# Loading the relation sums by due rounds, zeroing two tables in 24 steps, moving four dst rounds into attention and narrowing rowsg in a four-layer graph network

## The chip, the cores and the metric

The kernel runs on one core of one Trainium2 chip. The metric is the device time of one execution in microseconds (us). The kernel before took 3697.28 us in the median of three runs (3694.93 to 3700.2).

## The reference

Four graph layers work on x, 50,000 nodes of 128 floats, over 25,000 edges (src, dst, a type from 0 to 7; the edges are sorted by dst). Each layer takes the rectified layer norm of x and adds its result to x:

```python
h = relu(layernorm(x)); x = x + relu(segment_sum((h @ weight[type])[src], dst) + h @ self_loop + bias)
h = relu(layernorm(x)); x = x + attention(h)   # 4 heads: q of h[src], k and v of h[dst],
                                               # exp(clip(q.k)) / segment sum by src, times v, summed by src
h = relu(layernorm(x)); x = x + sage(h)        # two SAGE layers, mean of neighbours by dst, a layer norm behind each
h = relu(layernorm(x)); x = x + gcn(h)         # symmetric degree norm over the edges and self loops
```

## The kernel before

There are five phases in a row, one behind the other: REL (relation layer), ATT (attention), SAGE0, SAGE1 and GCN. Each has an edge part and a node part.

*Edge part.* 25,088 edges (196 tiles of 128) in 49 rounds of four tiles. POOL (GpSimd) issues, for each tile, an indirect DMA that gathers 128 rows from DRAM into `got` (L750). VectorE, ScalarE and TensorE normalise, transpose and multiply them. A product with a 0/1 matrix `eq` adds up the edges of one dst inside a tile, and POOL writes the segment sums into the DRAM table `sums` by an indirect DMA (`scatter`). In REL that happens in the same rounds, four rounds behind; in the SAGE phases and GCN the sums are first kept in SBUF (`parked`) and written after the edge rounds by `copy_parked` and `scatter_copied`. Attention adds its results into `attsums`, by src (`add_pair`, L811), four rounds behind its gathers. REL computes 8 typed products for a tile: VectorE masks the turned rows by type into `parked` (L1558), and TensorE multiplies them (L1204).

*Node part.* 98 groups of 512 nodes, a tile of 128 partitions x 4 nodes x 128 columns. SyncE (SP) alone issues the transfers. In iteration i its queue holds, in this order: `load_x(i)` (L631), `load_s(i-2)`, the sums of a group (L650), `store(i-9)` (L671; in REL, into `rows1`) and `row_stored(i-11)`, which waits until that store has landed and counts it. The lags are those of REL. `ring` is one SBUF buffer with slots: eight for x, four for sums, four for results. So `load_s(g)` in REL waits until the product of group g-4 is done (`n_y_ready`), and VectorE's `add_product(g)` (L1751), which writes a result slot, waits until store(g-4) has landed (`out_free`).

In an iteration of the REL node part VectorE runs, among others, `in_stats(i)` (L1674), `in_scales(i-1)`, `in_shifts(i-1)`, `add_product(i-4)`, `out_stats(i-5)`, `out_scales` and `out_shifts(i-6)` (L1743 is one of these). ScalarE normalises group i-1 and copies the turned group i-2; TensorE turns group i-1 (`bank<-ident,n_h`) and multiplies group i-3 (L1321, and L1324, which adds the sums).

*Zeroing.* `sums` is zeroed by SP at the start in ten DMAs, one behind the other; a scatter in REL waits by a table of rounds (`zero_due`) for the part that it writes. Then SP zeroes `attsums` and `rows1` in 49 steps (L581), each with one DMA per table (528 KB) from a tile of zeros; step r waits until REL round r has been turned (`turned`). Behind them two small DMAs write the rest. Only then does SP come to REL's node part, and before its first load it waits for all zeros and for all scatters of the 49 rounds.

*Due rounds.* Since the edges are sorted by dst, the sums of a group are complete after some round. In SAGE0, SAGE1 and GCN (`CHASED`), `load_s` reads this round from a table in SBUF (`due_i`, a register load at L648) and waits until POOL has counted so many rounds as landed (`rounds_landed`). In REL no such read is made.

*Passage to attention.* Attention needs rows by src and by dst. After the REL edge rounds POOL fetches the 196 tiles of dst rows from `rows1` into `parked` in 49 rounds (`fetch_dst`, L855, and `park_dst`), each as soon as SP has counted enough stored groups (`need_i`). Then POOL writes the mask `earlier`, for which it waits for the REL stores, and starts attention's rounds: `gather(0,1)`, `add_pair(r-4, 0)`, `gather(2,3)`, `add_pair(r-4, 1)`. DRAM rows are 132 floats wide (W: 128 and four for scalars of a row) in `rows1`, `rows2`, `rows3`, `rowsg` and the sums; `rowsg` lies between SAGE0 and SAGE1.

`run_steps` unrolls the head and tail of such a loop and runs the middle as a hardware loop with register indices.

Of the kernel before, what the change touches and what calls it, by code (L numbers as in the profile page):

```python
# [103 lines left out]
def gnn_stack_kernel(nc, x, src, dst, edge_type, w_rel, w_loop, b_loop, w_q, w_k, w_v,  # L104
# [33 lines left out]
    K = 4  # L138
# [5 lines left out]
    GOT = 4  # L144
    DEEP = 4


# [13 lines left out]
    with ctx:  # L161
# [66 lines left out]
        due_rounds = sb("due_rounds", [P, 1])  # L228
        due_f = sb("due_f", [P, len(CHASED)])
        due_i = sb("due_i", [1, len(CHASED), P], i32)  # L230
        zero_at = early(1)
# [96 lines left out]
        s_zero_tables = sem("s_zero_tables")  # L328
        s_gate = sem("s_gate")


# [4 lines left out]
        gathered_c = [Signal(sem(f"gathered_c{b}"), 16 * TPR) for b in range(GOT)]  # L336
        fetched = [Signal(sem(f"fetched{b}"), 16 * TPR) for b in range(2)]
        didx_ready = Signal(sem("didx_ready"), 1)
        dst_parked = Signal(sem("dst_parked"), 1, 2)
# [206 lines left out]
        ZERO_COUNT = ZPARTS + (1 if ZLEFT_A else 0) + (1 if ZLEFT - ZLEFT_A else 0)  # L546
        ZEROED_TABLES = 2 * (ROUNDS + 1)
        ZROUND = (PAD + 1) // (ROUNDS * P)
        assert 0 < PAD + 1 - ROUNDS * ZROUND * P <= P


        @block.sync
        def _(sp):
# [29 lines left out]

            run_steps(sp, [(zero_tables, 0)], ROUNDS, 1)
            for table in (attsums, rows1):
                sp.dma_start(table[ROUNDS * ZROUND * P:PAD + 1, :], zeros[0:PAD + 1 - ROUNDS * ZROUND * P, 0:W])\
                    .then_inc(s_zero_tables, 16)

            for phase in range(5):

                if phase == ATT:
                    sp.wait_ge(a_acc.sem, ROUNDS * 64)
                elif phase == REL:
                    sp.wait_ge(s_zero_sums, 16 * ZERO_COUNT)
                    sp.wait_ge(s_zero_tables, 16 * ZEROED_TABLES)
                    for b in range(2):
                        sp.wait_ge(scattered[b].sem, parity_first(1, b) * 16 * TPR)
                elif phase == SAGE0:
                    sp.wait_ge(s_due, 1)
# [13 lines left out]
                def load_x(g):  # L613
# [17 lines left out]
                    sp.dma_start(x_data(phase, g) if phase == REL else x_rows(phase, g), table[span(g), :].rearrange("(p k) c -> p k c", k=K))\  # L631
                        .then_inc(loaded[s].sem, 16)

                def load_s(g):
# [27 lines left out]
                def store(g):  # L662
                    s = g.mod(SLOTS)

                    sp.wait_ge(row_ready.sem, row_ready.after(g, phase * GROUPS))
                    if g.i is None and g.offset == GROUPS - 1:

                        o = (GROUPS - 2) % SLOTS
                        sp.wait_ge(stored[o].sem, 16 * (stores_before(phase, o) + (GROUPS - 2) // SLOTS + 1))
                    table = node_out[phase]  # L670
                    sp.dma_start(table[span(g), :].rearrange("(p k) c -> p k c", k=K),  # L671
                                 out_data(phase, g) if phase == GCN else out_rows(phase, g)).then_inc(stored[s].sem, 16)

# [17 lines left out]
        def _(pool):  # L691
# [35 lines left out]
            for phase in range(5):  # L727
# [74 lines left out]
                def add_pair(r, q):  # L802
# [7 lines left out]
                    for j in (2 * q, 2 * q + 1):  # L810
# [3 lines left out]
                            compute_op=ALU.add).then_inc(a_acc.sem, 16)  # L814

                if phase == ATT:

# [49 lines left out]
                if phase == REL:  # L867
# [248 lines left out]
        def _(pe):  # L1116
# [30 lines left out]
            pe.wait_ge(s_due_f, 1)  # L1147
            for n in range(len(CHASED)):
                last = nc.tensor.matmul(bank[1][0:1, n * P:(n + 1) * P], lhsT=due_f[:, n:n + 1], rhs=ident[:, :],
                                        start=True, stop=True)  # L1150
# [135 lines left out]
            def node_phase(phase):  # L1286
                mm = first(MATMUL, phase)

                def turn_rows(g):
# [7 lines left out]
                    for k in range(K):  # L1297
                        rows = x_rows(phase, g)[:, k, 0:D] if phase == SAGE1 else n_h[:, b, k, :]
                        last = nc.tensor.transpose(bank[b][:, k * P:(k + 1) * P], rows, ident[:, :])  # L1299
# [40 lines left out]
        def _(dve):  # L1340
# [76 lines left out]
            own.wait()  # L1417
            for n, phase in enumerate(CHASED):
                last = nc.vector.tensor_scalar(due_f[:, n:n + 1], due_rounds[:, :],
                                               float(rounds_landed.credit + parked_before(phase)), None, ALU.add)  # L1420
            last.then_inc(s_due_f, 1)
# [4 lines left out]
            dve.wait_ge(s_due_row, 1)  # L1426
            nc.vector.tensor_copy(due_i[0:1, :, :].rearrange("a n g -> a (n g)"), bank[1][0:1, 0:len(CHASED) * P])\
                .then_inc(s_due, 1)
# [225 lines left out]
            def node_phase(phase):  # L1654
# [139 lines left out]
                def mid_rows(g):  # L1794

                    rows = out_rows(phase, g)
                    dve.wait_ge(mid_scale.sem, mid_scale.after(g, first(MID_NORM, phase)))
                    out_free(dve, phase, g)
                    nc.vector.tensor_tensor(rows[:, :, 0:D], n_t[:, g.mod(DEEP), :, :],
                                            mid_a[:, g.mod(2), :].unsqueeze(2).to_broadcast([P, K, D]), ALU.mult)\  # L1800
                        .then_inc(row_ready.sem, 1)
# [82 lines left out]
```

## Time and profile before

| | |
|---|---|
| time, three runs | 3694.93, 3697.28, 3700.2 us |
| profiled execution, its time and its span | 3701.02 us, 3699.3 us |
| mean granted TensorE clock | 0.895 of 2.4 GHz |
| busy: TensorE (PE) / its weight loads (PEld) | 2617.9 us (71%) / 2288.0 us (62%) |
| busy: VectorE (DVE) | 2511.4 us (68%) |
| busy: ScalarE (ACT) | 1948.6 us (53%) |
| busy: GpSimd (POOL) | 2612.2 us (71%) |
| DMA | 638.73 MB, 173 GB/s in the mean |

By the timeline the REL edge part lies from about 65 to 608 us, REL's node part from 612 to 969, attention's rounds from 991 to 1655 and its nodes to 1915, SAGE0 to 2490, SAGE1 to 3115, GCN to 3695. How to read the rows further down: the timeline gives start and length in us, engine (SPq is a DMA issued by SP), line, operation, written<-read, count, and in brackets the idle time before it with what ended it. A group of instructions gives busy us and mean ns of one, then the idle us before them with the releasers.

### The profile page before, as it was taken

The numbers are of one execution on the slowest core, as the hardware profiler recorded it, in microseconds if no ns is written. First come the engines' busy times: TensorE is split into PE (matmuls) and PEld (weight loads), VectorE is DVE, ScalarE is ACT, GpSimd is POOL, SyncE is SP. The second block draws the span as 40 slices with busy tenths as digits, with TensorE's granted clock in tenths as the row PEclk, the third lists the DMA queues.
The fourth block names the chain that finished last, engine by engine and source line by source line (L and its number), as shares of the span: only waits on it lengthen the run. The fifth ranks groups of instructions, "written<-read, shape, count | busy, mean of one in ns | idle before, by whom it ended". The sixth has DMA issues, their size and how long they took to land. (4 is left out here: it accounts for less than half of the span.)

```text
span 3699.3 us, 82926 instructions
## 1 busy us (share of the span) xinstructions
PE 2617.9 (71%) x19724; PEld 2288.0 (62%) x19724; DVE 2511.4 (68%) x11513; ACT 1948.6 (53%) x5393; POOL 2612.2 (71%) x2673
## 2 busy tenths in 40 slices
PE   3899998888466666630018887767888775887888
PEld 3899997666465555530007765546776665776777
DVE  5677776889555445538864448883448887665998
ACT  1333334777454444421117777763446664776777
POOL 3677773666788888855457778767778784777876
PEclk9999999999787777765559999998999998999999
DMA  7544444888433333339972239982229997222998
GB/s 277 215 149 140 147 147 136 268 267 269 125 42 41 41 41 41 41 50 317 311 229 53 52 109 297 294 287 67 52 60 332 335 337 246 53 52 79 309 311 287
DMA packets 336597, 638.73 MB, mean 173 GB/s; under 512 B 62000, under 2 KB 90832, under 8 KB 335208
## 3 DMA queue, kind: packets, MB, share of 16 engines
q1 hardware_dynamic: 241758, 502.00, 41.0%
q0 software_dynamic: 90944, 133.85, 16.3%
q10 hardware_dynamic: 3786, 1.65, 0.2%
q8 instruction: 41, 0.67, 0.1%
q14 instruction: 68, 0.56, 0.0%
HBM read 371.35 MB, written 277.50 MB: 175 GB/s over the span
## 5 line engine op out<-in xcount | busy, mean ns | idle before, releaser
L750 POOL DMA_INDIRECT got<-rows,gidx x588 | 606.3, 1031 | 225.8 <-issue 173.3
L797 POOL DMA_INDIRECT sums<-got,sidx x588 | 614.9, 1046 | 168.7 <-issue 156.5
L1056 ACT ACTIVATE n_h<-ring 128x128 f32<-128x128 f32 x1176 | 482.7, 482 | 56.5 <-DVE ring L1730 45.8
L971 ACT ACTIVATE psum_out<-bank 128x132 f32<-128x132 f32 x784 | 218.8, 279 | 531.4 <-PE bank L1223 530.7
L1324 PE MATMUL bank<-ring,ident 128*128 128x128 f32 x2352 | 459.3, 277 | 0.0
L1204 PE MATMUL bank<-parked 128*128 128x128 f32 x3136 | 388.7, 278 | 11.9 <-DVE parked L1558 11.9
L1189 PE MATMUL bank<-ident,e_h 128*128 128x128 f32 x588 | 96.0, 287 | 408.0 <-ACT e_h L934 408.0
L1204 PEld LDWEIGHTS bank<-parked 128*128 128x128 f32 x3136 | 371.5, 194 | 13.7 <-issue 8.6
L811 POOL DMA_INDIRECT attsums<-ring,sidx x196 | 312.3, 1594 | 80.2 <-issue 64.5
L1324 PEld LDWEIGHTS bank<-ring,ident 128*128 128x128 f32 x2352 | 361.6, 194 | 0.0
L1461 DVE COPY gidx<-src_i 128x4 int32 (+1 forms) x227 | 45.2, 199 | 465.2 <-DMA got<-rows,gidx 204.4
L1223 PE MATMUL bank<-psum_out,eq 128*128 128x132 f32 x1568 | 351.7, 306 | 12.2 <-ACT psum_out L971 9.7
L1219 PE MATMUL bank<-msg,eq 128*128 128x132 f32 x1568 | 322.5, 287 | 24.5 <-issue 17.8
L1299 PE MATMUL bank<-ident,n_h 128*128 128x128 f32 x1176 | 200.1, 295 | 194.3 <-ACT n_h L1056 191.1
L1321 PE MATMUL bank<-w_t,n_ht 128*128 128x128 f32 x1568 | 284.6, 296 | 64.0 <-DMA ring<-sums 63.7
L1189 PEld LDWEIGHTS bank<-ident,e_h 128*128 128x128 f32 x588 | 65.5, 143 | 427.5 <-ACT e_h L934 409.7
L934 ACT ACTIVATE e_h<-got 128x128 f32<-128x128 f32 x588 | 282.5, 484 | 41.7 <-DMA got<-rows,gidx 34.2
L855 POOL DMA_INDIRECT got<-rows,didx x196 | 197.0, 1005 | 143.4 <-SPq L678 76.6
L1321 PEld LDWEIGHTS bank<-w_t,n_ht 128*128 128x128 f32 x1568 | 221.9, 198 | 117.0 <-DMA ring<-sums 90.9
L1299 PEld LDWEIGHTS bank<-ident,n_h 128*128 128x128 f32 x1176 | 129.2, 145 | 248.4 <-ACT n_h L1056 248.1
L1223 PEld LDWEIGHTS bank<-psum_out,eq 128*128 128x128 f32 x1568 | 236.1, 190 | 67.5 <-ACT psum_out L971 25.3
L1558 DVE SCALAR_TENSOR_TENSOR parked<-bank,e_ht 128x256 f32<-128x256 f32 x784 | 267.9, 417 | 9.4 <-PE bank L1159 7.8
(183 smaller groups left out, 7250.7 us busy)
## 6 DMA issues: line engine op xcount, KB each, us to landing
ring<-sums SPq DMA_DIRECT2D x392, 264.0 KB
ring<-rows SPq DMA_DIRECT2D x392, 264.0 KB, 4.7
rows<-ring SPq DMA_DIRECT2D x294, 264.0 KB
attsums<-parked SPq DMA_DIRECT2D x49, 528.0 KB
rows<-parked SPq DMA_DIRECT2D x49, 528.0 KB
ring<-attsums SPq DMA_DIRECT2D x98, 264.0 KB
rowsg<-ring SPq DMA_DIRECT2D x98, 264.0 KB
ring<-rowsg SPq DMA_DIRECT2D x98, 264.0 KB
```

Source lines behind the costliest of these rows:

```text
L750: pool.indirect_dma_start(out=got[:, b, j, 0:width], out_offset=None, in_=table[:, :], in_offset=bass.IndirectOffsetOnAxis(ap=gidx[:, b, j ...
L797: pool.indirect_dma_start(out=sums[:, :], out_offset=bass.IndirectOffsetOnAxis(ap=sidx[:, b, j:j + 1], axis=0), in_=got[:, b, j, :], in_of ...
L811: pool.indirect_dma_start(out=attsums[:, :], out_offset=bass.IndirectOffsetOnAxis(ap=sidx[:, b, j:j + 1], axis=0), in_=att_out[:, b, j, :] ...
L934: last = nc.scalar.activation(e_h[:, b, j, :], got[:, c, j, 0:D], ACT.Relu, bias=got[:, c, j, COL_C:COL_C + 1], scale=got[:, c, j, COL_A:C ...
L1056: last = nc.scalar.activation(n_h[:, b, k, :], x_data(phase, g)[:, k, :], ACT.Relu, bias=x_col(phase, g, k, COL_C), scale=x_col(phase, g, ...
L1204: last = nc.tensor.matmul(o, lhsT=e_htm[:, h, rel, at:at + P], rhs=w_rel_sb[:, rel, :], start=(rel == 0), stop=(rel == NREL - 1))
L1219: nc.tensor.matmul(o, lhsT=eq[:, b, j, 0, :], rhs=msg[:, b, j, :], start=True, stop=False)
L1223: nc.tensor.matmul(o, lhsT=eq[:, b, j, 1, :], rhs=carried, start=False, stop=True)\
L1299: last = nc.tensor.transpose(bank[b][:, k * P:(k + 1) * P], rows, ident[:, :])
L1321: last = nc.tensor.matmul(o, lhsT=n_ht[:, b, k * P:(k + 1) * P], rhs=node_w[phase], start=(bias is None), stop=(not summed and k == K - 1))
L1324: last = nc.tensor.matmul(o, lhsT=ident[:, :], rhs=s_rows(phase, g)[:, k, 0:D], start=False, stop=(bias is None or k == K - 1))
L1558: last = nc.vector.scalar_tensor_tensor(out=e_htm[:, h, rel, :], in0=type_bank[b][:, at:at + 2 * P], scalar=float(rel), in1=e_ht[:, b, at: ...
```

## The change

1. The zeroing of `attsums` and `rows1` takes 24 steps of twice the rows (two DMAs of about 1.08 MB each), paced by the turns of rounds 0 to 23; four DMAs write the rest.
2. REL's node part waits for the zeros and for the table of due rounds, no longer for all scatters. `load_s` reads a due round in REL too and waits for `rounds_landed`, which POOL now also counts in REL (`rel_landed`, six rounds behind a gather). So SP can load x and the first sums while the edge rounds still run.
3. Of the dst fetches the last four rounds (16 tiles) are made in attention's first four rounds, straight into `parked` (`late_dst`); `dst_parked`, for which ScalarE waits in every attention round, is counted two rounds later for these four. POOL sets the last tile to zero before it fetches the others.
4. `rowsg` is 128 wide: SAGE0 stores from a dense tile, SAGE1 loads x into one.

```diff
+    LATE = 4
-    rowsg = nc.dram_tensor("rowsg", (N, W), fp32, kind="Internal").ap()
+    rowsg = nc.dram_tensor("rowsg", (N, D), fp32, kind="Internal").ap()
...
-            return dense(g.mod(8)) if phase == REL else x_rows(phase, g)[:, :, 0:D]
+            return dense(g.mod(X_SLOTS.get(phase, 8))) if phase in (REL, SAGE1) else x_rows(phase, g)[:, :, 0:D]
...
-        ZROUND = (PAD + 1) // (ROUNDS * P)
+        ZSTEPS = ROUNDS // 2
+        ZROUND = (PAD + 1) // (ZSTEPS * P)
...
-            run_steps(sp, [(zero_tables, 0)], ROUNDS, 1)
+            run_steps(sp, [(zero_tables, 0)], ZSTEPS, 1)
...
                 elif phase == REL:
                     sp.wait_ge(s_zero_sums, 16 * ZERO_COUNT)
                     sp.wait_ge(s_zero_tables, 16 * ZEROED_TABLES)
-                    for b in range(2):
-                        sp.wait_ge(scattered[b].sem, parity_first(1, b) * 16 * TPR)
-                elif phase == SAGE0:
                     sp.wait_ge(s_due, 1)
...
-                    if phase in CHASED:
+                    if phase in SEG_PHASES:
 
                         gate(sp)
-                        base = rounds_landed.credit + parked_before(phase)
-                        due = sp.value_load(due_i[0:1, CHASED.index(phase), at(g)], min_val=base, max_val=base + ROUNDS)
+                        base = rounds_landed.credit + seg_index(phase) * ROUNDS
+                        due = sp.value_load(due_i[0:1, seg_index(phase), at(g)], min_val=base, max_val=base + ROUNDS)
                         sp.wait_ge(rounds_landed.sem, due)
...
+                def rel_landed(r):
+                    b = r.mod(2)
+                    pool.wait_ge(scattered[b].sem, scattered[b].after(r.div(2), parity_first(seg_index(phase), b)))
+                    pool.sem_inc(rounds_landed.sem, 1)
...
+                def late_dst(r):
+                    if r.i is None and r.offset < LATE:
+                        f = ROUNDS - LATE + r.offset
+                        for j in range(TPR):
+                            t = f * TPR + j
+                            pool.indirect_dma_start(
+                                out=parked[:, t, :], out_offset=None, in_=rows1[:, :],
+                                in_offset=bass.IndirectOffsetOnAxis(ap=dst_i[:, t:t + 1], axis=0),
+                                bounds_check=bound, oob_is_err=False).then_inc(late_fetched[r.offset].sem, 16)
+                    if r.i is None and 2 <= r.offset < LATE + 2:
+                        pool.wait_ge(late_fetched[r.offset - 2].sem, 16 * TPR)
+                        pool.sem_inc(dst_parked.sem, 1)
...
-                                     (lambda r: gather(r, range(2, 4)), 0), (lambda r: add_pair(r, 1), 4)],
+                                     (lambda r: gather(r, range(2, 4)), 0), (late_dst, 0), (lambda r: add_pair(r, 1), 4)],
...
-                    run_steps(pool, [(gather, 0), (scatter, 3 + extra(phase))], ROUNDS, 2, behind=1)
+                    run_steps(pool, [(gather, 0), (scatter, 3 + extra(phase)), (rel_landed, 5 + extra(phase))], ROUNDS, 2, behind=1)
...
-                    run_steps(pool, [(fetch_dst, 0), (park_dst, 1)], ROUNDS, 2, behind=2)
+                    nc.gpsimd.memset(parked[:, TILES - 1, :], 0.0).then_inc(s_padded, 1)
+                    pool.wait_ge(s_padded, 1)
+                    run_steps(pool, [(fetch_dst, 0), (park_dst, 1)], ROUNDS - LATE, 2, behind=2)
...
-            return dense(RING - 4 + g.mod(4)) if phase == GCN else out_rows(phase, g)[:, :, 0:D]
+            return dense(RING - 4 + g.mod(4)) if phase in (SAGE0, GCN) else out_rows(phase, g)[:, :, 0:D]
```

Two places in the order of the instructions. First SP's queue in one iteration of REL's node loop, before. `stored5`, `n_y_used`, `n_y_ready` and `row_ready` are the semaphores waited for; an ISA row is a semaphore instruction, and a REGISTER_ALU row an index computation.

```order
L617 REGISTER_ALU [waits stored5]
L631 ISA [waits n_y_used]
L631 DMA ring<-in_x_dram 128x512
L650 ISA [waits n_y_ready]
L650 DMA ring<-sums 128x528
L665 REGISTER_ALU
L671 ISA [waits row_ready]
L671 DMA rows<-ring 128x528
```

The same iteration with the change:

```order
L621 REGISTER_ALU [waits stored5]
L635 ISA [waits n_y_used]
L635 DMA ring<-in_x_dram 128x512
L652 ISA [waits n_y_ready]
L652 TENSOR_LOAD due_i
L652 ISA x2
L654 ISA [waits rounds_landed]
L654 DMA ring<-sums 128x528
L669 REGISTER_ALU
L675 ISA [waits row_ready]
L675 DMA rows<-ring 128x528
```

Between the wait for the products and the load of the sums stand now a register load, two semaphore instructions and a second wait; the store is behind them as it was behind the load. Second, POOL's queue where attention starts, before (`earlier` lies in `ring`, a row of the mask is `ring<-ring`):

```order
L818 MEMSET ring 128x512 [waits stored4,stored5,stored3,stored6,stored2,stored7,stored1,stored0]
L820 AFFINE_SELECT ring<-ring 128x512 [waits s_earlier]
L750 DMA got<-rows,gidx 128x132 [waits gidx_ready,a_h]
L750 DMA got<-rows,gidx 128x132 x3
L750 DMA got<-rows,gidx 128x132 [waits gidx_ready,a_h]
L750 DMA got<-rows,gidx 128x132 x3
```

And with the change:

```order
L840 MEMSET ring 128x512 [waits stored4,stored5,stored3,stored6,stored2,stored7,stored1,stored0]
L842 AFFINE_SELECT ring<-ring 128x512 [waits s_earlier]
L754 DMA got<-rows,gidx 128x132 [waits gidx_ready,a_h]
L754 DMA got<-rows,gidx 128x132 x3
L830 DMA parked<-rows,dst_i 128x132 x4
L754 DMA got<-rows,gidx 128x132 [waits gidx_ready,a_h]
L754 DMA got<-rows,gidx 128x132 x3
L830 DMA parked<-rows,dst_i 128x132 x4
```

Behind the four gathers of each of the first four rounds stand now the four fetches of a dst round; the mask still waits for the stores of every slot.

## Rows read from the trace of the kernel before

**Rows 1.** Timeline of one relation round.
```profile
196.26 0.33 SPq L581 DMA_DIRECT2D attsums<-parked  x1
...
200.40 1.00 POOL L750 DMA_INDIRECT got<-in_x_dram,gidx  x1 [0.30 <-issue]
...
203.09 0.17 DVE L1461 COPY gidx<-src_i 128x4 int32 x1 [2.05 <-DMA got<-in_x_dram,gidx]
...
204.47 2.73 DVE L1558 SCALAR_TENSOR_TENSOR parked<-bank,e_ht 128x256 f32<-128x256 f32 x8
...
206.90 0.33 SPq L581 DMA_DIRECT2D attsums<-parked  x1
...
207.54 1.95 PE L1204 MATMUL bank<-parked 128*128 128x128 f32 x16
```

**Rows 2.** Timeline of the relation rounds while the DMA rings were full.
```profile
111.25 0.38 SPq L581 DMA_DIRECT2D attsums<-parked  x1
...
119.61 0.99 POOL L750 DMA_INDIRECT got<-in_x_dram,gidx  x1 [0.30 <-issue]
...
126.34 0.44 SPq L581 DMA_DIRECT2D attsums<-parked  x1
...
126.95 0.41 DVE L1461 COPY gidx<-src_i 128x4 int32<-128x4 int32 x1 [8.36 <-DMA got<-in_x_dram,gidx]
...
129.33 0.46 PE L1219 MATMUL bank<-msg,eq 128*128 128x132 f32 x2 [3.16 <-issue]
...
131.09 3.68 PE L1204 MATMUL bank<-parked 128*128 128x128 f32 x16 [1.08 <-DVE parked L1558]
```

**Rows 3.** Window table: start:end, length, PE, PEld, DVE, ACT, POOL busy, clock, DMA share, GB/s.
```profile
110.00:120.00 10.00, 9.62 (x90) 9.42 (x88) 8.32 (x31) 3.91 (x11) 6.52 (x8) 1.00 0.85 322
```

**Rows 4.** Timeline of the passage from relation rounds to node part.
```profile
612.20 1.32 SPq L631 DMA_DIRECT2D ring<-in_x_dram  x3
613.57 0.43 SPq L650 DMA_DIRECT2D ring<-sums  x1
...
614.83 0.87 DVE L1674 BATCH_NORM_STATS2 in_stats<-ring 128x6 f32<-128x128 f32 x4 [6.79 <-DMA ring<-in_x_dram]
```

**Rows 5.** Groups by line, VectorE, 660 to 950 us.
```profile
L1751 DVE SCALAR_TENSOR_TENSOR ring<-bank,ring 128x512 f32<-128x512 f32 x84 | 57.3, 682 | 27.1 <-DMA rows<-ring 24.7 <-PE bank L1324 1.4
```

**Rows 6.** Waits of VectorE, 660 to 950 us: total, times, longest.
```profile
DVE ring L1751 <- DMA rows<-ring: 24.7, 37, 1.5
```

**Rows 7.** Timeline of the relation node loop.
```profile
799.71 0.35 SPq L671 DMA_DIRECT2D rows<-ring  x1
...
803.81 0.69 DVE L1751 SCALAR_TENSOR_TENSOR ring<-bank,ring 128x512 f32<-128x512 f32 x1 [0.87 <-DMA rows<-ring]
...
809.54 0.33 SPq L650 DMA_DIRECT2D ring<-sums  x1
...
810.13 0.35 SPq L671 DMA_DIRECT2D rows<-ring  x1
```

**Rows 8.** Timeline of the passage from relation nodes to attention.
```profile
966.15 0.17 DVE L1743 SCALAR_TENSOR_TENSOR ring<-out_mv,ring 128x4 f32<-128x4 f32 x1
...
991.27 1.05 POOL L750 DMA_INDIRECT got<-rows,gidx  x1 [0.50 <-issue]
...
1012.13 1.00 POOL L750 DMA_INDIRECT got<-rows,gidx  x1 [0.30 <-issue]
```

**Rows 9.** Waits of POOL, 1014 to 1620 us: total, times, longest.
```profile
POOL attsums L811 <- ACT ring L1030: 4.9, 16, 0.3
```

**Rows 10.** One line's instructions, L648: ns least/median/most, first and last start.
```profile
L648 SPq TENSOR_LOAD <-due_i x294: 263/644/1289, 1921.9 to 3685.0; - x147
```

**Rows 11.** Timeline of SP's queue in SAGE0's node part.
```profile
2336.57 0.34 SPq L631 DMA_DIRECT2D ring<-rows  x1
...
2338.22 0.33 SPq L650 DMA_DIRECT2D ring<-sums  x1
```

**Rows 12.** Window table of SAGE1's node part, columns as in rows 3.
```profile
2940.00:3040.00 100.00, 79.21 (x593) 65.78 (x591) 90.25 (x368) 61.54 (x197) 80.23 (x86) 1.00 1.00 336
```

More of the change, by code:

```diff
@@ L228, in gnn_stack_kernel @@
         due_rounds = sb("due_rounds", [P, 1])
-        due_f = sb("due_f", [P, len(CHASED)])
-        due_i = sb("due_i", [1, len(CHASED), P], i32)
+        due_f = sb("due_f", [P, len(SEG_PHASES)])
+        due_i = sb("due_i", [1, len(SEG_PHASES), P], i32)
         zero_at = early(1)
@@ L329, in gnn_stack_kernel @@
         s_gate = sem("s_gate")
+        s_padded = sem("s_padded")
         gidx_ready = Signal(sem("gidx_ready"), 1)
@@ L337, in gnn_stack_kernel @@
         fetched = [Signal(sem(f"fetched{b}"), 16 * TPR) for b in range(2)]
+        late_fetched = [Signal(sem(f"late_fetched{r}"), 16 * TPR) for r in range(LATE)]
         didx_ready = Signal(sem("didx_ready"), 1)
@@ L546, in gnn_stack_kernel @@
         ZERO_COUNT = ZPARTS + (1 if ZLEFT_A else 0) + (1 if ZLEFT - ZLEFT_A else 0)
-        ZEROED_TABLES = 2 * (ROUNDS + 1)
-        ZROUND = (PAD + 1) // (ROUNDS * P)
-        assert 0 < PAD + 1 - ROUNDS * ZROUND * P <= P
+        ZSTEPS = ROUNDS // 2
+        ZROUND = (PAD + 1) // (ZSTEPS * P)
+        ZTAIL = PAD + 1 - ZSTEPS * ZROUND * P
+        ZEROED_TABLES = 2 * (ZSTEPS + 2)
+        assert ZTAIL // P and ZTAIL % P
         @block.sync
@@ L582, in zero_tables @@
                                  zeros[:, 0:ZROUND * W]).then_inc(s_zero_tables, 16)
-            run_steps(sp, [(zero_tables, 0)], ROUNDS, 1)
+            run_steps(sp, [(zero_tables, 0)], ZSTEPS, 1)
             for table in (attsums, rows1):
-                sp.dma_start(table[ROUNDS * ZROUND * P:PAD + 1, :], zeros[0:PAD + 1 - ROUNDS * ZROUND * P, 0:W])\
+                sp.dma_start(table[ZSTEPS * ZROUND * P:PAD + 1 - ZTAIL % P, :].rearrange("(p r) c -> p (r c)", p=P),
+                             zeros[:, 0:ZTAIL // P * W]).then_inc(s_zero_tables, 16)
+                sp.dma_start(table[PAD + 1 - ZTAIL % P:PAD + 1, :], zeros[0:ZTAIL % P, 0:W])\
                     .then_inc(s_zero_tables, 16)
@@ L630, in load_x @@
                     table = node_in[phase]
-                    sp.dma_start(x_data(phase, g) if phase == REL else x_rows(phase, g), table[span(g), :].rearrange("(p k) c -> p k c", k=K))\
+                    sp.dma_start(x_data(phase, g) if phase in (REL, SAGE1) else x_rows(phase, g), table[span(g), :].rearrange("(p k) c -> p k c", k=K))\
                         .then_inc(loaded[s].sem, 16)
@@ L671, in store @@
                     sp.dma_start(table[span(g), :].rearrange("(p k) c -> p k c", k=K),
-                                 out_data(phase, g) if phase == GCN else out_rows(phase, g)).then_inc(stored[s].sem, 16)
+                                 out_data(phase, g) if phase in (SAGE0, GCN) else out_rows(phase, g)).then_inc(stored[s].sem, 16)
                 def row_stored(g):
@@ L1147, in _ @@
             pe.wait_ge(s_due_f, 1)
-            for n in range(len(CHASED)):
+            for n in range(len(SEG_PHASES)):
                 last = nc.tensor.matmul(bank[1][0:1, n * P:(n + 1) * P], lhsT=due_f[:, n:n + 1], rhs=ident[:, :],
@@ L1297, in turn_rows @@
                     for k in range(K):
-                        rows = x_rows(phase, g)[:, k, 0:D] if phase == SAGE1 else n_h[:, b, k, :]
+                        rows = x_data(phase, g)[:, k, :] if phase == SAGE1 else n_h[:, b, k, :]
                         last = nc.tensor.transpose(bank[b][:, k * P:(k + 1) * P], rows, ident[:, :])
@@ L1417, in _ @@
             own.wait()
-            for n, phase in enumerate(CHASED):
+            for n, phase in enumerate(SEG_PHASES):
                 last = nc.vector.tensor_scalar(due_f[:, n:n + 1], due_rounds[:, :],
-                                               float(rounds_landed.credit + parked_before(phase)), None, ALU.add)
+                                               float(rounds_landed.credit + seg_index(phase) * ROUNDS), None, ALU.add)
             last.then_inc(s_due_f, 1)
@@ L1794, in mid_rows @@
                 def mid_rows(g):
-                    rows = out_rows(phase, g)
+                    rows = out_data(phase, g)
                     dve.wait_ge(mid_scale.sem, mid_scale.after(g, first(MID_NORM, phase)))
                     out_free(dve, phase, g)
-                    nc.vector.tensor_tensor(rows[:, :, 0:D], n_t[:, g.mod(DEEP), :, :],
+                    nc.vector.tensor_tensor(rows, n_t[:, g.mod(DEEP), :, :],
                                             mid_a[:, g.mod(2), :].unsqueeze(2).to_broadcast([P, K, D]), ALU.mult)\
```

2 lines of the change are left out of this document (1 added, 1 removed).

## The prediction, made before the changed kernel ran

> **What bounds the kernel now.** I read the busy times by window first, then the timeline at four places (a relation round, the passage into the relation node pass, that pass, the passage into attention), then the waits of VectorE, POOL and SP. No one engine bounds the program: each stage has its own bound, so each part is priced in its stage.
>
> *Relation rounds (until 608 us).* One round takes 10.64 us, the distance of two zero steps that follow the turns. VectorE's place in it has almost no slack: the last gather leaves at 200.40, VectorE waits for it until 203.09 (2.05 us idle), prepares the next products until 207.20, and TensorE takes them at 207.54 [rows 1]. A gather that lands more than 0.34 us later stops TensorE. While the DMA rings were full of zero writes, which moved 322 GB/s, this happened: the gather issued at 119.61 was there at 126.95, 7.3 us after its issue instead of 2.7; TensorE then stood for 3.16 + 1.08 us and ran 16 products in 3.68 us instead of 1.95 [rows 1 to 3]. One such stall costs 3.16 + 1.08 + 1.73 = 6.0 us.
>
> *Passage to the node pass.* SP, which waits for all scatters, issues x at 612.20; VectorE starts at 614.83 after 6.79 us idle, so its last relation instruction ended at 608.04 [rows 4].
>
> *Relation node pass (612 to 969 us).* In the window 660 to 950 the pace is 290/84 = 3.45 us per group. VectorE works (290 - 27.1)/84 = 3.13 us of this; its only real wait, 24.7 us in 37 of the 84 groups, is for a store of rows1 that frees an out slot [rows 5, 6]. The way round: add_product(i-4), at 803.81, is followed on VectorE by in_shifts(i-1), which releases normalise(i-1) on ScalarE, the turn on TensorE and behind it products(i-2). These release load_s(i+2) on SP at 809.54, and only behind that, in SP's order, does store(i-5) leave at 810.13. That store must land before add_product(i-1), three VectorE iterations later. 810.13 - 803.81 = 6.3 us, and a landing that VectorE waited for took 803.81 - 799.71 = 4.1 us: 10.4 us for three groups, 3.47 each, the measured pace [rows 7]. A loop through SP's queue bounds this stage.
>
> *Passage to attention.* VectorE's last row is ready at 966.32; POOL goes on with dst fetches and issues attention's first gather at 991.27. From there it issues without a stop: 16 gathers of four rounds until the fifth round's first at 1012.13, (1012.13 - 991.27)/16 = 1.30 us each [rows 8]. In the 600 us that follow, the other engine that POOL waits for longest keeps it 4.9 us in all [rows 9]. So POOL bounds attention from its first gather on.
>
> **The change part by part.** The profiled execution took 3701.0 us, span 3699.3; this is 3.7 above the median of the runs, and I subtract it at the end.
>
> 1. *Zeroing in 24 steps.* The bytes are the same, the steps twice as large. SP starts them at 111.25, and seven steps of 1.08 MB leave nearly in a row until 126.34 [rows 2]. At that rate of turns five are done at the start; five steps of 2.16 MB are 10.8 MB, at 322 GB/s 34 us, and further steps fall due meanwhile (a round takes 10.6 to 16.6 us, a step 6.7): the rings stay full for about ten steps, to 111 + 67 = 178 us, some four to five rounds longer than now. The delay of one stall gives the next gather its time, so I count one in two rounds: two more stalls, +12 us. Bounds: 0 (the gathers slip between) and +24 (every round, or longer waits behind larger packets). From there to step 24 each burst starts with the round's gathers, as now, and lasts 6.7 us instead of 3.4; the last gather, 4 us into it, would land about 1 us late, 0.34 of it slack. 13 rounds, every second one: +4 (0 to +13). Sum +16, range 0 to +35. After step 24 nothing is gained: TensorE's own round stays.
>
>  The Trainium skill (DMA: Bandwidth & Descriptors, Queues, rings and completion order) says that a DMA engine alternates between its queues packet by packet. By that rule a gather packet would wait for one zero packet at a time, and this part would be near 0. The trace disagrees in the full-ring stretch, where the landing went from 2.7 to 7.3 us.
>
> 2. *x and sums ahead, the wait for all scatters gone.* SP is through with zeroing by step 24, and x of seven groups and sums of four (all that the slots allow) lie in SBUF long before 608 us. VectorE goes straight on: -6.8 us. That burst (2.9 MB) can cost one round a stall; it is inside the range of part 1. Nothing is late next: the sums of the first groups landed rounds ago.
>
> 3. *The due value in each load_s.* Each load_s of the pass now reads its round from SBUF between its wait for the products and its DMA. In the SAGE and GCN passes this register load took 0.26 to 1.29 us, median 0.64 [rows 10]; with all that goes with it, a load_s there left 2338.22 - 2336.91 = 1.31 us after the end of the load_x issue before it, where the relation pass needed 613.57 - 613.52 = 0.05 [rows 4, 11]. I take 1.05 us (0.6 to 1.26). Queued behind it on SP are the store and the next load_x, and VectorE waits for the store. The loop becomes 10.4 + 1.05 = 11.45 us, a third is 3.82: +0.35 us per group if all hang on it, 98 x 0.35 = +34. Not all do: 37 of 84 waited. These take it whole, the others first use up slack. I take 0.26 on the mean, +25 us. Lower bound 0: a slower pass leaves the rings emptier, and the landing of 4.1 us could fall by 1 us. A gain has no way in. Upper +34.
>
> 4. *Four dst rounds moved.* The fetches that POOL makes now between 966.3 and 991.3 leave its path there. But POOL may not start attention before the last row has landed: ready at 966.32, landed some 2.5 us later (an estimate, below the 4.1 us under load), 969. From there it needs about 2 us for its mask, then 32 DMAs instead of 16: 969 + 2 + 32 x 1.30 = 1012.6, where the fifth round's gather stood at 1012.13 [rows 8]. The 16 late fetches, 20.9 us, run where POOL has no slack, so the part is worth nothing by itself: +1 (-5 to +3). What ends last is now the store, so shifts of the node pass (parts 2 and 3) go through to attention.
>
> 5. *rowsg 128 wide.* 8.2 KB less of 264 KB per store and per load. SAGE1's node pass has full rings (share 1.00, 336 GB/s): 98 x 8.2 KB = 0.8 MB, -2.4 us at most there [rows 12]; SAGE0's follows POOL's scatters and gains little. I take -2 (-4 to 0).
>
> 6. *Small.* A fourth due column in setup, and on POOL a wait with an increment per relation round, for a scatter issued two rounds before: 0 (0 to +4), covered by the 0.34 us of slack in a round.
>
> Sum: +16 - 6.8 + 25 + 1 - 2 = +33; 3701 + 33 - 3.7 = 3730 us.
>
> **The rivals.**
> - *The gathers slip between the zero packets* (the page's rule above): part 1 is 0, 3714 us. For it: the present bursts of 1.08 MB do no harm. Against it: rows 2.
> - *The due read is hidden:* landings shorten by what SP adds. Part 3 is 0: 3697.3 + 16 - 6.8 + 1 - 2 = 3705. Against it: the read stands behind SP's wait for the products, not beside it.
> - *Faster:* neither is paid, since the loop tolerates a later store as in the 47 groups that did not wait, and the early start goes through: -6.8 + 1 - 2 = -8, 3689 us. It decides where the store still lands within two VectorE iterations (about 6.3 us) of its row.
> - *The late fetches hide:* if attention's first rounds were bound by ScalarE and TensorE and not by POOL, 20.9 us vanish: 3709 with parts 1 and 3 paid, 3668 with neither. Against it: rows 9.
>
> **How the numbers follow.** Chances: forecast 0.45 (own range 3718 to 3760), gathers slip between 0.23, due read hidden 0.12, faster 0.13, late fetches hidden 0.07. 0.2% (7.4 us) is about what a measurement of this kernel can tell from no change. Faster by more: most of the fourth case and part of the last, 0.17; slower: the first two, half of the third and some of the last, 0.70; within: the remaining 0.13. Range 3685 to 3760: it takes in the upper bounds of parts 1 and 3 short of their joint extreme, and reaches down into the faster case.
>
> **What would show it.** Part 1: gathers landing 5 us or more after their issue until about 180 us, and the relation rounds ending 5 to 30 us later (right), or as now (wrong). Part 2: VectorE's first statistics right behind its last relation instruction. Part 3: VectorE's wait for rows1 stores rising from 25 to about 50 us and a pace near 3.7 us; an unchanged pace makes the prediction wrong. Part 4: attention's first gather about 2 us behind the last store's landing, POOL idle before it, and the fifth round 42 us later.

## The result, and the profile after

The changed kernel took 3739.3 us in the median of four runs (3736.81 to 3749.05), the kernel before 3698.74 us beside it: 40.6 us slower, a ratio of 1.0108 (95% interval 1.0076 to 1.014). The forecast was 3730 us, 33 us slower. Two executions at a lower granted clock (0.56 and 0.70 instead of about 0.89), one of the kernel before and one of the last version below, are left out of the medians. The spans of the profiled executions, 3699.3 and 3737.9 us, differ by 38.6 us. The stages, cut at the first or last instruction of a kind in the timeline (us):

| stage | before | after | difference | forecast |
|---|---|---|---|---|
| to the issue of the last relation scatter | 610.0 | 630.9 | +20.9 | +16 |
| from there to VectorE's first node statistics | +4.8 | -2.0 | -6.9 | -6.8 |
| relation nodes, to the issue of the last store | 351.6 | 374.4 | +22.8 | +25 |
| from there to attention's first gather | 24.8 | 3.6 | -21.2 | together +1 |
| attention rounds, to the last add | 662.7 | 684.5 | +21.8 | |
| attention nodes | 264.3 | 262.9 | -1.4 | 0 |
| SAGE0, to its last store | 581.2 | 577.8 | -3.4 | together -2 |
| SAGE1, to its last store | 623.4 | 629.3 | +5.9 | |
| GCN, to the end | 576.4 | 576.7 | +0.3 | 0 |

*Relation rounds.* The timeline while the rings are full, after (start and length in us, engine, line, operation, written<-read, count, idle time before it with what ended it):

```profile
145.83 1.00 POOL L754 DMA_INDIRECT got<-in_x_dram,gidx  x1 [0.30 <-issue]
...
152.90 0.17 DVE L1485 COPY gidx<-src_i 128x4 int32<-128x4 int32 x1 [8.10 <-DMA got<-in_x_dram,gidx]
...
155.29 0.46 PE L1243 MATMUL bank<-msg,eq 128*128 128x132 f32 x2 [2.99 <-issue]
...
157.06 3.68 PE L1228 MATMUL bank<-parked 128*128 128x128 f32 x16 [1.08 <-DVE parked L1582]
```

This is the stall of [rows 2], the same 3.68 us for 16 products included, now two rounds further on, where the kernel before had none. In both stalls TensorE had stood for some 4 us, and while the 16 products ran the granted clock was 0.50 of 2.4 GHz (the third number from the right, columns as in [rows 3]; the kernel before first):

```profile
131.20:134.60 3.40, 3.40 (x16) 3.40 (x17) 3.40 (x10) 0.49 (x1) 0.13 (x1) 0.50 0.78 287
157.10:160.50 3.40, 3.40 (x16) 3.40 (x17) 3.38 (x10) 0.49 (x1) 0.36 (x1) 0.50 1.01 388
```

The rings are full (share 1.01, the number behind the clock) until a little after 160 us in the changed kernel:

```profile
150.00:160.00 10.00, 5.93 (x39) 5.52 (x38) 6.92 (x26) 2.70 (x7) 5.77 (x6) 0.86 1.01 395
160.00:170.00 10.00, 9.70 (x90) 9.48 (x90) 6.67 (x28) 3.63 (x11) 5.01 (x5) 0.97 0.45 178
```

Later, in a round behind a single step:

```profile
240.16 0.33 SPq L586 DMA_DIRECT2D attsums<-parked  x1
...
244.15 1.00 POOL L754 DMA_INDIRECT got<-in_x_dram,gidx  x1 [0.30 <-issue]
...
248.26 0.17 DVE L1485 COPY gidx<-src_i 128x4 int32 x1 [5.09 <-DMA got<-in_x_dram,gidx]
...
249.66 2.75 DVE L1582 SCALAR_TENSOR_TENSOR parked<-bank,e_ht 128x256 f32<-128x256 f32 x8
...
252.46 2.05 PE L1228 MATMUL bank<-parked 128*128 128x128 f32 x16 [0.69 <-DVE parked L1582]
```

Against [rows 1] the last gather is there 4.1 us after its issue instead of 2.7, and TensorE waits 0.69 us for the masked rows. From the turns (TensorE's first transpose of each round), the changed kernel falls behind by 8.4 us in rounds 9 to 12, 7.7 in rounds 13 to 24, and 5.1 in rounds 25 to 27, where x and the first sums are loaded; elsewhere it is 0.4 us ahead. These sizes vary between executions: the five profiles of further versions below with the same zero steps show 8.5 to 12.1, 5.9 to 7.7 and 5.2 to 6.8 us.

*Passage to the nodes.* VectorE's timeline, against [rows 4]:

```profile
628.76 0.18 DVE L1554 RECIPROCAL inv_count<-psum_out 128x4 f32<-128x4 f32 x1 [5.70 <-ACT psum_out L995]
628.86 0.84 DVE L1698 BATCH_NORM_STATS2 in_stats<-ring 128x6 f32<-128x128 f32 x4
```

The first statistics stand right behind the last relation instruction.

*Node pass.* VectorE's additions among the groups by line, 690 to 980 us (against [rows 5]):

```profile
L1775 DVE SCALAR_TENSOR_TENSOR ring<-bank,ring 128x512 f32<-128x512 f32 x78 | 53.5, 686 | 42.5 <-DMA rows<-ring 40.2 <-PE bank L1348 1.9
```

Its wait for stores in the same stretch (total, times, longest; against [rows 6]):

```profile
DVE ring L1775 <- DMA rows<-ring: 40.2, 49, 1.7
```

And the timeline, against [rows 7]:

```profile
829.66 0.69 DVE L1775 SCALAR_TENSOR_TENSOR ring<-bank,ring 128x512 f32<-128x512 f32 x1 [1.00 <-DMA rows<-ring]
...
836.12 0.33 SPq L654 DMA_DIRECT2D ring<-sums  x1
...
836.72 0.36 SPq L675 DMA_DIRECT2D rows<-ring  x1
```

290/78 = 3.72 us per group instead of 3.45. The wait for stores grew from 24.7/84 = 0.29 to 40.2/78 = 0.52 us per group, and from the addition to the store that leaves behind the due read there are 836.72 - 829.66 = 7.1 us instead of 6.3. Over 70 groups of the pass the medians are 7.06 and 6.30 us. The read itself, one line's instructions in this pass (ns least/median/most, first and last start):

```profile
L652 SPq TENSOR_LOAD <-due_i x86: 262/270/662, 662.6 to 977.0; - x86
```

It is shorter than the 644 ns of [rows 10].

*Passage to attention,* POOL's timeline, against [rows 8]:

```profile
1005.40 0.53 POOL L840 MEMSET ring<- 128x512 f32 x1 [2.95 <-DMA rows<-ring]
...
1006.79 1.05 POOL L754 DMA_INDIRECT got<-rows,gidx  x1 [0.17 <-issue]
...
1048.92 1.00 POOL L754 DMA_INDIRECT got<-rows,gidx  x1 [0.30 <-issue]
```

POOL waits for the last store's landing; the fifth round's first gather leaves 1048.92 - 1006.79 = 42.1 us after the first.

*SAGE1's nodes,* the window table (as [rows 12]):

```profile
2883.00:3083.00 200.00, 160.66 (x1177) 134.36 (x1176) 180.43 (x727) 123.63 (x392) 163.78 (x181) 0.98 1.00 330
```

The rings are as full as before and move 330 GB/s instead of 336.

### The profile page after: what moved, and what is told of

It is laid out like the page before. It is cut to its first block and busy times, and to the rows that moved or that the text cites. A ratio compares the mean times of both kernels' runs of the same rounds, so it can differ in the third digit from the quotient of the medians.

```text
span 3737.9 us, 83246 instructions
## 1 busy us (share of the span) xinstructions
PE 2637.2 (71%) x19726; PEld 2306.3 (62%) x19726; DVE 2514.3 (67%) x11514; ACT 1952.9 (52%) x5393; POOL 2602.4 (70%) x2666
## 3 DMA queue, kind: packets, MB, share of 16 engines
q1 hardware_dynamic: 234846, 500.39, 40.6%
## 5 line engine op out<-in xcount | busy, mean ns | idle before, releaser
L877 POOL DMA_INDIRECT got<-rows,didx x180 | 181.4, 1008 | 151.3 <-SPq L682 90.4
L774 POOL DMA_INDIRECT sums<-psum_out,sidx x196 | 193.7, 988 | 128.3 <-DVE sidx L1547 38.0
L1247 PEld LDWEIGHTS bank<-psum_out,eq 128*128 128x128 f32 x1568 | 236.9, 190 | 67.5 <-ACT psum_out L995 25.6
```

What stands on the lines that cost most here:

```text
L1247: nc.tensor.matmul(o, lhsT=eq[:, b, j, 1, :], rhs=carried, start=False, stop=True)\
```

## The experiments

Each of the eleven versions was timed in at least five executions beside the kernel before, which took 3703.0 to 3703.7 us in these series and 3698.74 us beside the changed kernel. So versions are compared by their ratios and by the stages of their profiles. The first four undo one part of the change each.

**Zeroing back in 49 steps.**

```diff
-        ZSTEPS = ROUNDS // 2
+        ZSTEPS = ROUNDS
...
```

> The changed kernel with the zeroing back in 49 steps of half the size, everything else as changed. My theory (the larger zero bursts overlap the gathers, and each late gather moves the whole round): the last relation scatter comes about 21 us earlier (about 610 us instead of 630.9), VectorE still goes straight on into the node pass, and the time is 3739 - 21 = 3718 us. Rival (the relation rounds are later because of what else is new in them, POOL's count of landed rounds and the early loads): the last scatter stays near 631 us and the time near 3739 us. In between, the share of the early loads (5 us at round 25) would move to the end of the rounds instead of vanishing: 3723 us.

Measured 3720.9 us, ratio 1.0041 (1.0026 to 1.0057). The last scatter leaves at 610.94 us, and VectorE starts without a wait:

```profile
608.82 0.18 DVE L1552 RECIPROCAL inv_count<-psum_out 128x4 f32<-128x4 f32 x1 [5.70 <-ACT psum_out L993]
608.92 0.84 DVE L1696 BATCH_NORM_STATS2 in_stats<-ring 128x6 f32<-128x128 f32 x4
```

All but 1 us of the 20.9 belong to the size of the steps and to the burst of loads behind them; here that burst starts at 589 us, behind the last gather, and costs nothing. POOL's count of landed rounds, which is still there, costs no more than that 1 us.

**No due read in the relation loop.**

```diff
-                    if phase in SEG_PHASES:
+                    if phase == REL and g.i is None and g.offset == S_SLOTS:
+                        for b in range(2):
+                            sp.wait_ge(scattered[b].sem, parity_first(1, b) * 16 * TPR)
+                    if phase in CHASED or phase == REL and g.i is None and g.offset < S_SLOTS:
```

> The changed kernel, but the relation pass reads the due round only for its first four groups; before the fifth group's sums SP waits once for all scatters. My theory (the read lies in a loop through SP's queue, and the store behind it is what VectorE waits for): the relation node pass loses the 22.8 us that it gained in length, VectorE's wait for rows1 stores falls from 0.52 to about 0.3 us per group, and the time is 3739 - 23 = 3716 us. Rival (the read is hidden and the pass is longer for another reason, such as the stalled passage or fetches that collide with it): the pass keeps its 374 us and the time stays near 3739 us.

Measured 3723.99 us, ratio 1.0055 (1.004 to 1.007). The pass takes 356.4 us instead of 374.4, and VectorE's waits, 690 to 970 us, over 81 groups are back at 0.29 us per group:

```profile
DVE ring L1778 <- DMA rows<-ring: 23.8, 41, 1.4
```

Against the changed kernel's profile the read costs 18 us. The six other profiles with the read and the old order of SP's queue show passes of 365.9 to 374.9 us; the mean of all seven is 371.5, so by them the read costs 15 us, and some of the 22.8 us is the spread between executions. From the addition to the store it is 6.31 us again in the median.

**rowsg 132 wide again.**

```diff
-    rowsg = nc.dram_tensor("rowsg", (N, D), fp32, kind="Internal").ap()
+    rowsg = nc.dram_tensor("rowsg", (N, W), fp32, kind="Internal").ap()
```

and its loads and stores in the strided form.

> The changed kernel with rowsg 132 wide again, stored and loaded in the strided form. The forecast's step (0.8 MB less in full DMA rings, worth 2 us): 3741 us, SAGE1's node part longer. What the one pair of traces suggests (SAGE0's node part 3.5 us shorter, SAGE1's 5.6 us longer): SAGE1's pass loses 5.6 us, SAGE0's gets 3.5 us, 3737 us. Third possibility: the 5.6 us in SAGE1 are the spread between executions: 3739 us, and SAGE1's node part keeps its length.

Measured 3735.36 us, ratio 1.009 (1.0074 to 1.0107), which alone can't be told from the changed kernel. The window of SAGE1's nodes moves 338 GB/s again, and the phase takes 624.9 us:

```profile
2884.00:3084.00 200.00, 161.14 (x1197) 134.67 (x1197) 180.17 (x733) 122.92 (x396) 164.62 (x178) 0.99 1.00 338
```

Of the thirteen profiles of this study the five with 132 columns show 620.1 to 624.9 us for SAGE1 (623.1 in the mean), the eight with 128 show 627.2 to 631.6 (629.2). SAGE0 shows 575.3 to 585.3 us, with no such split. So the narrow table costs SAGE1 about 6 us and gives SAGE0 nothing that can be seen. The 6 us lie behind the last gather of SAGE1's edge rounds, in the node part: 362.8 to 367.8 us with 132 columns, 370.1 to 374.5 with 128.

**No dst round moved.**

```diff
-    LATE = 4
+    LATE = 0
```

> The changed kernel with no dst rounds moved (all 49 fetched behind the relation rounds). My theory (the 16 fetches cost POOL the same 21 us in either place, since POOL bounds attention): attention's first gather comes about 20 us later, its last add stays within 3 us of the changed kernel's 1691 us, 3739 us. Rival 1 (the moved fetches run beside nothing and are a pure addition, since the place they left was idle anyway): 3739 - 21 = 3718 us. Rival 2 (the moved fetches hide in attention's first rounds): 3739 + 15 = 3754 us or more.

Measured 3744.93 us, ratio 1.0112 (1.0095 to 1.0129). POOL's timeline has the first gather 1022.29 - 996.74 = 25.6 us behind the issue of the last store, and the rounds take 663.5 us: 689.1 together against 688.0. By these profiles my theory holds; the part is worth nothing that can be told here.

```profile
1017.77 1.00 POOL L877 DMA_INDIRECT got<-rows,didx  x1 [0.30 <-issue]
...
1022.29 1.05 POOL L754 DMA_INDIRECT got<-rows,gidx  x1 [0.17 <-issue]
```

**The same 24 steps in DMAs half as large.**

```diff
-                    sp.dma_start(table[bass.ds(r.scaled(ZROUND * P), ZROUND * P), :]...
+                    for h in range(2):
+                        sp.dma_start(table[bass.ds(r.scaled(ZROUND * P, h * half * P), half * P), :]...
...
```

> The changed kernel with each zero DMA of 1.08 MB issued as two of 0.54 MB, one behind the other: the same 24 steps and bytes, but a DMA packet (one partition's run of rows) is 4.2 KB instead of 8.4 KB. Theory A (bytes in the rings decide: a gather that leaves 4 us into a burst of 6.7 us is late by what is still in flight): steps 13 to 24 keep landings of about 3.85 us and lose 1.2 us in every second round, 3739 us. Theory B (a gather's packet waits for one packet of the other queue at a time, so the size of a packet decides): the landings in these steps fall from 3.85 to about 3.2 us, those of the full stretch from 7 to about 5, and the time by about 10 us to 3729 us.

Measured 3732.27 us, ratio 1.0083 (1.0066 to 1.0099), which alone can't be told from the changed kernel. From issue to landing the last gathers of rounds 13 to 24 take 3.58 us in the mean; it was 3.77 in the changed kernel and 2.58 before. In rounds 8 to 11 they take 5.6 to 7.0 us, in the changed kernel 5.8 to 8.0. So theory A carries nearly all of the landing: it goes with the bytes in flight, and little with the size of a packet.

The cost fell more than the landings: rounds 13 to 24 cost 5.0 instead of 7.7 us, rounds 25 to 27 2.5 instead of 5.1. The granted clock shows where part of it went. In the changed kernel it fell to half, 1.2 GHz, for 3.4 us at 228.8 and again at 344.9 us; here it stayed at 2.4 GHz from 163 to 626 us. The five other profiles with the full-size steps, issued at the same place, have a fall near 345 us too (345 to 349). The same 16 products and the same window, the changed kernel first:

```profile
345.35 3.43 PE L1228 MATMUL bank<-parked 128*128 128x128 f32 x16 [1.10 <-DVE parked L1582]
340.00:350.00 10.00, 6.21 (x41) 5.80 (x41) 8.32 (x31) 2.71 (x7) 5.04 (x5) 0.83 0.77 265
342.11 2.05 PE L1231 MATMUL bank<-parked 128*128 128x128 f32 x16 [1.09 <-DVE parked L1585]
340.00:350.00 10.00, 8.58 (x80) 8.40 (x81) 7.29 (x26) 2.97 (x9) 6.13 (x7) 1.00 0.88 286
```

TensorE had stood for 2.69 and 1.10 us before the products in the first case, for 0.86 and 1.09 in the second. At 228.8 us it had stood for 0.55 and 1.17 us in the changed kernel, against 0.30 and 1.12 here. Why the gather of round 25 landed after 4.87 us here and after 6.43 in the changed kernel, no run tells.

The Trainium skill (DMA: Bandwidth & Descriptors, Queues, rings and completion order) says that an engine changes between its queues packet by packet. By that rule, as an estimate, packets of half the size would have freed the gathers of about half of the delay; 0.19 of 1.19 us is what they freed.

**The store ahead of the sums.**

```diff
+                if phase == REL:
+                    stages = [(load_x, 0), (store, store_lag), (load_s, s_lag)]
```

> The changed kernel, but in an iteration of the relation pass SP issues the store ahead of the load of the sums; the due read stays where it is. My theory (the store's place behind the load and its read closes the loop through SP's queue): VectorE's wait for rows1 stores falls from 0.52 us per group to under 0.1, the pass comes down from 374 us to between 322 us (VectorE's own 3.17 us per group) and 350 us (if full DMA rings take the place), 3688 to 3715 us. Rival (the store waits for its row there and holds up the loads, or the landing and not the issue is what is late): the pass keeps 374 us or grows, 3739 us or more.

Measured 3705.22 us, ratio 1.0007 (0.9996 to 1.0017), with the read in place. The pass takes 334.5 us, and VectorE's additions, 690 to 940 us, wait 5.0 us in 76 groups:

```profile
L1777 DVE SCALAR_TENSOR_TENSOR ring<-bank,ring 128x512 f32<-128x512 f32 x76 | 50.7, 667 | 5.0 <-DMA rows<-ring 4.8
```

The timeline of SP's queue in the same pass:

```profile
805.88 0.34 SPq L635 DMA_DIRECT2D ring<-in_x_dram  x1
806.48 0.36 SPq L675 DMA_DIRECT2D rows<-ring  x1
808.47 0.34 SPq L654 DMA_DIRECT2D ring<-sums  x1
```

The store leaves 2.0 us ahead of the sums, for which SP waits until the products are done. The row was ready by then; its place in the queue had held it. That is the loop of the prediction.

**All findings together:** 49 steps, no read in the loop, rowsg 132 wide, the store first; the early loads and the moved dst rounds stay. The edits are those above.

> All that the runs so far point to: zeroing in 49 steps, the due read for the first four groups alone, rowsg 132 wide, and the store ahead of the sums in the relation pass; the early loads and the four moved dst rounds stay. My theory: relation rounds end at 610 us, VectorE starts at once, the node pass takes 322 to 345 us instead of 351.6, attention starts 3.5 us behind the last store and carries 21 us more: 3699 - 6 - 6 to -30 = 3663 to 3687 us. Rival (the terms don't add, since a quicker relation pass ends in the same full DMA rings): 3692 us, the early start alone.

Measured 3675.69 us, ratio 0.9928 (0.9914 to 0.9942): the fastest version. The pass takes 328.2 us, and VectorE, 670 to 920 us, no longer waits for stores:

```profile
L1778 DVE SCALAR_TENSOR_TENSOR ring<-bank,ring 128x512 f32<-128x512 f32 x77 | 50.8, 659 | 0.1
```

**Narrow rowsg in a table of the old size.**

```diff
-    rowsg = nc.dram_tensor("rowsg", (N, D), fp32, kind="Internal").ap()
+    rowsg = nc.dram_tensor("rowsg", (N * W // D + 1, D), fp32, kind="Internal").ap()[0:N, :]
```

> The changed kernel with rowsg 128 wide but with 51,563 rows (the last 1,563 unused), so that it takes as many bytes of DRAM as the 132-wide table did. Theory A (the dense width itself makes SAGE1's pass slower, 629 us from SAGE0's last store to SAGE1's instead of 624): 629 us, the time stays at 3739 us. Theory B (the smaller table moves the tables that follow it, and with them how the streams of the pass meet in DRAM): 624 us, 3734 us.

Measured 3745.53 us, ratio 1.0111 (1.0095 to 1.0126); SAGE1 takes 628.2 us, and its window shows the lower rate:

```profile
2890.00:3090.00 200.00, 156.87 (x1168) 131.34 (x1167) 178.25 (x723) 121.99 (x391) 164.62 (x183) 0.99 0.99 329
```

The width itself does it, not the place of the tables behind it, as far as the size of this one sets that place. The narrow width changes the rows in DRAM and the tile in SBUF at once; no run takes the two apart.

**The kernel before with the store first.** The edit of the sixth run, in the kernel before.

> The kernel before with one edit: SP issues the store ahead of the load of the sums in the relation pass. My theory (the loop through SP's queue was there before the change, and the read only lengthened it): VectorE's wait for rows1 stores goes, the pass falls from 351.6 us to about 330 us, 3699 - 20 = 3679 us; beside the version that also starts early and moves four dst rounds (3676 us) this leaves 3 to 6 us for those two parts. Rival (the quicker pass needs the sums and x that the early start has loaded): 345 us or more, 3693 us.

Measured 3685.95 us, ratio 0.9956 (0.9942 to 0.9969). The pass takes 329.3 us without any early load, and the wait for stores is gone from VectorE's row, 660 to 940 us:

```profile
L1753 DVE SCALAR_TENSOR_TENSOR ring<-bank,ring 128x512 f32<-128x512 f32 x87 | 57.3, 659 | 1.1 <-PE bank L1326 1.1
```

The loop was there before the change. Of the 22 us that the pass lost in length, some 17 reached the end (3702.99 us beside it for the kernel before): POOL's dst fetches became the later chain (attention's first gather 30.7 us behind the last store instead of 24.8).

**The steps behind the gathers.**

```diff
+                ahead = r.back(-2)
+                b = ahead.mod(2)
+                sp.wait_ge(gathered[b].sem, gathered[b].after(ahead.div(2), parity_first(0, b)))
...
-            run_steps(sp, [(zero_tables, 0)], ZSTEPS, 1)
+            run_steps(sp, [(zero_tables, 0)], ZSTEPS, 2)
```

> The changed kernel with each zero step r waiting, beside the turn of round r, until the gathers of round r+2 have landed: same 24 steps, same sizes, other place in the round. My theory (a burst costs time only where it overlaps the last gather): the last gathers of rounds 13 to 24 land after 2.6 us again instead of 3.85, these rounds take 10.64 to 10.8 us each, and 8 of the 21 us go: 3731 us; the stalls at the start stay, since steps are in arrears there. Rival (the size of a step costs by itself, wherever it stands in a round): 3739 us.

Measured 3728.18 us, ratio 1.0063 (1.005 to 1.0076). The last scatter leaves at 617.4 us instead of 630.9. In the timeline of a late round the gather lands as in [rows 1], and the step follows:

```profile
215.76 1.00 POOL L757 DMA_INDIRECT got<-in_x_dram,gidx  x1 [0.30 <-issue]
...
218.53 0.18 DVE L1488 COPY gidx<-src_i 128x4 int32 x1 [2.20 <-DMA got<-in_x_dram,gidx]
...
218.61 0.33 SPq L589 DMA_DIRECT2D attsums<-parked  x1
```

From the turn of round 12 to that of round 24 it takes 129.3 us, where the kernel before took 129.7 and the changed one 137.4. A step of twice the size costs nothing where no gather runs into it.

**The fastest version without moved dst rounds.** LATE = 0 in it.

> The version of all the findings (3676 us), but with no dst round moved. My theory (16 fetches cost POOL 21 us in either place): attention's first gather comes about 21 us later behind the last store and its last add at the same time within 3 us, 3676 us. Rival (POOL falls behind the quicker pass, and fetches moved out of it are a gain): 3681 us or more.

Measured 3678.89 us, ratio 0.9938 (0.9925 to 0.9951), against 0.9928 with them: the intervals overlap. In the two profiles the passage grows by 26.2 us (7.4 to 33.6) and attention's rounds shrink by 19.8 (682.7 to 662.9). My theory had equal sizes; the 6.4 us between them speak for the rival, though the times can't decide it. The ninth run, also with a quick pass and no round moved, points the same way: passage and rounds take 693.2 us there and 696.5 here, against 690.1 with the rounds moved. In POOL's timeline a dst round behind the pass costs 6.5 us with its copies and waits (the first fetches of two rounds at 1007.31 and 1013.83 in the fourth run), and 4 x 1.30 = 5.2 us in attention.

## Why the prediction was right, step by step

The time lay inside the range, and the likeliest case took place. That the sum came within 8 us of it is in part luck: parts 1 and 5 came some 5 us dearer each than forecast, part 3 cheaper.

- *What bounds each stage.* Right. The loop through SP's queue was shown from both sides: an instruction more in it lengthened the pass, and taking the store out of it removed VectorE's wait (sixth and ninth run). I had read the loop, but priced only the added wait; that the same loop was worth more than the whole change I had not drawn from it.
- *Part 1 (zeroing).* The mechanism and the sign were right, the sizes came out otherwise. Gathers landed 5 us or more after their issue until 179 us, as expected, though the rings were full only until about 162 us and not until 178. That cost 8.4 us instead of 12 in this execution (8.5 to 12.1 in the five others): two more stalls came, and the second was a small one. The last 1.73 us of the price of a stall I took from the trace without its cause; the granted clock of 0.50 is what stands beside it. The steps after them were mis-sized the other way: 7.7 us instead of 4, with landings 1.2 us late where I had taken 1, and with the clock at half for 3.4 us once. The burst of x and sums, left inside the range at "one round a stall", took 5.1 us that belonged in the sum. The rival in which gathers slip between the zero packets fell with the landings of rounds 8 to 11, 5.8 to 8.0 us where the kernel before had 2.6 to 5.9, and the fifth run showed that smaller packets change little in them.
- *Part 2 (early start).* -6.9 us against -6.8; the ninth and the last run, which differ by little else, are 3685.95 - 3678.89 = 7.1 us apart, with intervals that just overlap.
- *Part 3 (due read).* The place was right; 25 us in the sum, 15 to 18 by the second run. The mis-sized term is the added time of a load_s: I took 1.05 us from phases in which the register load lasts 0.64 us, and here it lasted 0.27 us. The loop from addition to store became 0.76 us longer in the median (7.06 against 6.30), between my 1.05 and its lower bound of 0.6. That the rest of the 22.8 us is spread I take from six profiles, not from repeats of one kernel.
- *Part 4 (dst rounds).* -21.2 and +21.8: worth nothing, as said, and for the reason given, POOL's issue. Where the pass is quicker and POOL the later chain, the move gains 6.4 us by the profiles; the times, 3.2 us apart, can't tell it from nothing.
- *Part 5 (rowsg).* This step failed: -2 us expected, about +6 measured in SAGE1. I divided fewer bytes by an unchanged rate; the rate fell by 2%. By SP's packet records of 200 us (2850 to 3050 and 2883 to 3083), half of all packets of 2112 B took 86 ns or less both times, and half of those of 2048 B 84 ns or less. The mean over all rose from 100.2 to 101.5 ns, and it is made by a few: 3.9% took over 150 ns before, 4.4% after. Why there are more of these stays open.
- *Part 6.* Nothing, as said (first run).

The Trainium skill (DMA: Bandwidth & Descriptors, How a descriptor splits into AXI transactions) says that a run that starts on a 256-byte boundary needs no extra transaction. No run here shows a gain from that: 84 ns against 86 is a ratio of 0.98, and the bytes alone, 2048 against 2112, give 0.97.

## What to carry to other kernels

On a queue that works in order, look at what stands between a ready transfer and its issue: a store behind a wait for something else closes a loop, and where this loop bounds the stage, any instruction put into that wait is paid in every turn. Splitting the same bytes into fewer, larger bursts is free only if a burst ends before the next latency-bound transfer starts. Where DMA engines are full, fewer bytes are a gain only if the rate holds, and that has to be measured.

## What the runs showed of the hardware

- A register load from SBUF on SP took 0.27 us in the relation pass (86 of them) and 0.64 us in the median in later phases of the kernel before.
- A gather that ran into a burst of 2.16 MB landed 1.2 us late in the mean with packets of 8.4 KB, and 1.0 us late with packets of 4.2 KB.
- After TensorE had stood for some 4 us in a stall, the granted clock was 0.50 for 3.4 us, and 16 products took 3.68 us instead of 1.95.
- With rows of 512 B instead of 528 in one of the four streams that SP issues, full DMA engines moved 330 and 329 GB/s instead of 336 and 338.
